# Three experts' shares spread by TensorE, and unit-matrix products in TensorE's idle time

## The diff under test

In `experts`, three rows of the opening group's shares no longer come from DRAM. After the combine weights are transposed and copied, PE multiplies a column of the unit matrix, broadcast to 128 columns, by the transposed weights, which puts one row of them into all 128 partitions of a PSUM bank; ACT copies the bank to the share buffer. This is done for rows 0 and 1 behind the opening gate products and for row 2 behind the last group's transposition. The six other rows are loaded in three pieces (1, 2 and 3 rows), each with its semaphore. POOL's wait for the early pieces goes, since only the ninth chunk waits there.

In `heads`, PE multiplies the unit matrix in bf16 by itself, 512 columns a product, into a PSUM bank that is no longer read: two products ahead of the last batch's turn of its output, and 4 (first layer) or 12 (second layer) behind the last step.

```diff
@@ -40,6 +40,7 @@
 SHIFT = 2
 FA, SA, LA, MA, VA = 5, 4, 3, 3, 3
 EPS = 1e-5
+FILL = 4, 12
 
 
 class At:
@@ -1040,6 +1041,11 @@
                 need(pe, qk_ready, min(2 * NG_ALL, qk) if t.reg is None else qk)
                 nc.tensor.transpose(ps_shiftT, neg_max[(t.k + MA - 1) % 2][:].rearrange("q a h -> q (a h)"), ident[:]).then_inc(shiftT_made, 1)
 
+            def keep_busy(n):
+
+                for _ in range(n):
+                    nc.tensor.matmul(ps_exp[:, 0, :].rearrange("s (u q) -> s u q", u=HU), identb[:], identb[:].unsqueeze(1).to_broadcast([S, HU, S]), start=True, stop=True)
+
             def turn_spread(t):
 
                 pe.wait_ge(spread_ready, t.batch(1, 0))
@@ -1076,6 +1082,9 @@
                 if nxt:
                     turn_shift(t)
                 if t.has(2, NB_ALL + 1):
+                    if t.reg is None and t.k == NB_ALL + 1:
+                        pe.wait_ge(exp_done, PAIRS * NB_ALL)
+                        keep_busy(2)
                     turn_o(t)
                 if front:
                     transpose_x(t)
@@ -1100,6 +1109,8 @@
                         pe.wait_ge(v_ready, NG_ALL)
                     for j in FRONTS.get(t.k, ()):
                         follow.pe_front(pe, Turn(None, j))
+                    if t.k == NB_ALL + 2:
+                        keep_busy(FILL[masked])
 
             def lead_emit(t):
                 if t.reg is None and t.k == lead.join + 2:
@@ -1500,8 +1511,11 @@
     ADD_C = 6
     NORM_C = (1, 3, 5)
     AHEAD = GATES
-    HEAD_ROWS = 2
-    share_head, x_stored = sem("share_head"), sem("x_stored")
+    CAST = 3
+    share_cast, share_kept = sem("share_cast"), sem("share_kept")
+    PIECES = (CAST, CAST + 1, CAST + 3, rows)
+    share_piece = {at: share_loaded[0] if to == rows else sem(f"share_piece{at}") for at, to in zip(PIECES, PIECES[1:])}
+    x_stored = sem("x_stored")
     FIRST, LAST, LOOP_FROM, LOOP_TO = -1, NMG + 1, 3, NMG - 1
 
 
@@ -1555,9 +1569,9 @@
             sp.wait_ge(cT_stored, 16 * (h + 1))
 
         store_combine(0)
-        for these, semaphore in ((slice(0, HEAD_ROWS), share_head), (slice(HEAD_ROWS, rows), share_loaded[0])):
-            sp.dma_start(share[0][:, these].rearrange("f e b t -> f (e b t)").unsqueeze(1),
-                         cT_dram[0:1, these, :, :].rearrange("g e b t -> g (e b t)").partition_broadcast(128)).then_inc(semaphore, 16)
+        for at, to in zip(PIECES, PIECES[1:]):
+            sp.dma_start(share[0][:, at:to].rearrange("f e b t -> f (e b t)").unsqueeze(1),
+                         cT_dram[0:1, at:to, :, :].rearrange("g e b t -> g (e b t)").partition_broadcast(128)).then_inc(share_piece[at], 16)
 
         def emit(t):
             if t.has(0, NMG - 2):
@@ -1607,12 +1621,7 @@
                 b = buffer(t, c)
                 if c in both:
                     if c == both[0]:
-                        if t.k == 0 and t.reg is None and row < HEAD_ROWS:
-                            pool.wait_ge(share_head, 16)
-                        else:
-                            pool.wait_ge(share_loaded[t.k % 2], t.uses(16, 1))
-                    if t.k == 0 and t.reg is None and row == HEAD_ROWS:
-                        pool.wait_ge(share_loaded[0], 16)
+                        pool.wait_ge(share_loaded[t.k % 2], t.uses(16, 1))
                     pool.wait_ge(act_ready, t.batch(C, c + 1))
                     need(pool, hidden_ready, t.batch(C, c + 1 - 2))
                     nc.gpsimd.tensor_tensor(as_group(shared_out[c % 2][:]), as_group(act_out[c % 2][:]), share[t.k % 2][:, row, :, :],
@@ -1750,16 +1759,16 @@
                 nc.vector.tensor_tensor(hidden[b][:], shared_out[c % 2][:],
                                         ps_up[:, (t.k * n_up + up_at[c]) % UPS, :], ALU.mult).then_inc(hidden_ready, 1)
             else:
-                if c == 0:
-                    if t.k == 0 and t.reg is None:
-                        dve.wait_ge(share_head, 16)
-                    else:
-                        dve.wait_ge(share_loaded[t.k % 2], t.uses(16, 1))
-                if t.k == 0 and t.reg is None and row == HEAD_ROWS:
-                    dve.wait_ge(share_loaded[0], 16)
+                of = share[t.k % 2][:, row, :, :]
+                if t.k == 0 and t.reg is None:
+                    if row < CAST:
+                        dve.wait_ge(share_kept, row + 1)
+                    elif row in share_piece:
+                        dve.wait_ge(share_piece[row], 16)
+                elif c == 0:
+                    dve.wait_ge(share_loaded[t.k % 2], t.uses(16, 1))
                 dve.wait_ge(act_ready, t.batch(C, c + 1))
-                nc.vector.tensor_tensor(as_group(hidden[b][:]), as_group(gate_of(t, c)), share[t.k % 2][:, row, :, :],
-                                        ALU.mult).then_inc(hidden_ready, 1)
+                nc.vector.tensor_tensor(as_group(hidden[b][:]), as_group(gate_of(t, c)), of, ALU.mult).then_inc(hidden_ready, 1)
 
         def take_lo(t, c, group=0):
             if c in lo_by_dve:
@@ -1846,12 +1855,20 @@
             need(act, down_done, t.batch(C, group * C + c + 1 - HB))
             nc.scalar.copy(hidden_hi[b][:], hidden[b][:]).then_inc(hi_ready, 1)
 
+        def keep_share(row):
+
+            act.wait_ge(share_cast, row + 1)
+            nc.scalar.copy(share[0][:, row, :, :], ps_cT).then_inc(share_kept, 1)
+
         for c in range(EARLY):
             squash(Turn(None, 0), c)
         keep_combine(act, 0)
         for c in range(EARLY, AHEAD):
             squash(Turn(None, 0), c)
+        keep_share(0)
+        keep_share(1)
         act_front(act, Turn(None, NMG - 1))
+        keep_share(2)
 
         def emit(t):
             now, prev = t.has(0, NMG - 1), t.has(1, NMG)
@@ -1956,6 +1973,15 @@
                 last = nc.tensor.transpose(ps_cT[:, q, :], combine[:, 2 * q:2 * q + 2].rearrange("s g e b -> s (g e b)"), ident[:])
             last.then_inc(cT_made, 1)
 
+        def spread_share(row):
+
+            pe.wait_ge(cT_ready, 1)
+            need(pe, share_kept, row)
+            for j in range(MG):
+                at = row * MG + j
+                last = nc.tensor.matmul(ps_cT[:, j, :], ident[:, at:at + 1].to_broadcast([128, 128]), combineT[:, 0, :], start=True, stop=True)
+            last.then_inc(share_cast, 1)
+
         pe.wait_ge(xl_ready, 2)
         for c in range(EARLY):
             first_products(Turn(None, FIRST), c, 1)
@@ -1963,7 +1989,10 @@
         turn_combine(0)
         for c in range(EARLY, GATES):
             first_products(Turn(None, FIRST), c, 1)
+        spread_share(0)
+        spread_share(1)
         pe_front(pe, Turn(None, NMG - 1))
+        spread_share(2)
         for c in range(GATES, LAG):
             first_products(Turn(None, FIRST), c, 1)
         pair_steps(pe, emit, FIRST + 1, LOOP_FROM, LOOP_TO, LAST)
```

## The program it belongs to

```python
x = x + _L0_attn_ref(_layernorm(x), ...)        # 16 heads of 8, 4 heads of keys
x = x + _L0_xattn_ref(_layernorm(x), ctx, ctx, ...)   # 16 heads of 8
x = x + _L0_ffn_ref(_layernorm(x), ...)         # 8 experts of 256, top 2, one shared
x = x + _L1_attn_ref(_layernorm(x), ...)        # 4 heads of 64, relative bias
x = x + _L1_xattn_ref(_layernorm(x), ctx, ctx, mask, ...)   # 16 heads of 8, masked
x = x + _L1_ffn_ref(_layernorm(x), ...)

def _moe_forward(x, router_w, w1, w2, shared_gate_up, shared_down, shared_gate_w):   # _L1_ffn_ref
    probs = jax.nn.softmax(xf @ router_w, axis=-1)
    topw, topi = jax.lax.top_k(probs, K)
    combine = jnp.zeros((n, E), dtype=probs.dtype).at[jnp.arange(n)[:, None], topi].add(topw)
    h = jax.nn.silu(jnp.einsum('nd,edf->nef', xf, w1))
    ye = jnp.einsum('nef,efd->ned', h, w2)
    routed = jnp.einsum('ne,ned->nd', combine, ye)
    gu = xf @ shared_gate_up
    gate, up = (gu[:, :F], gu[:, F:])
    shared = jax.nn.silu(gate) * up @ shared_down
    shared = jax.nn.sigmoid(xf @ shared_gate_w) * shared
    return routed + shared
```

## Where the time went without the edit

| | |
|---|---|
| median of 3 runs | 1061.87 us (1055.96 to 1066.47) |
| profiled execution | 1058.44 us |
| its span | 1056.0 us |
| mean granted clock of PE | 0.967 |
| PE busy | 916.3 us (87%) |
| DVE busy | 809.2 us (77%) |
| ACT busy | 664.1 us (63%) |
| POOL busy | 649.1 us (61%) |
| chain that ended last | PE 48%, DVE 17%, POOL 10%, issue 9%, DMA 9%, ACT 3% |

### Its profile

One profiled execution on the slowest core, in us unless ns is written; L12 is line 12 of the kernel. 1 busy time (PEld: TensorE's weight loads), 2 busy tenths in 40 slices (PEclk: granted clock), 3 DMA queues, 4 the chain that ended last, 5 costly groups with the idle time before them and its releaser, 6 DMA issues.

```text
span 1056.0 us, 33094 instructions
## 1 busy us (share of the span) xinstructions
PE 916.3 (87%) x10494; PEld 668.7 (63%) x10494; DVE 809.2 (77%) x2110; ACT 664.1 (63%) x1609; POOL 649.1 (61%) x1020
## 2 busy tenths in 40 slices
PE   3599888888988779999998889887999998678997
PEld 1366656666656668777776677664556555556885
DVE  6389978788979688888886888765777766667675
ACT  1178778777777444555666887663666666456775
POOL 8857788887776477610785785168668842324443
PEclk9999999999999789999998999998999999889999
DMA  5786568876686011332431111035555640154551
GB/s 147 166 177 138 126 135 179 194 180 142 133 198 186 12 48 59 108 92 76 114 106 47 36 29 52 12 65 132 123 119 138 151 98 4 46 195 139 200 199 30
DMA packets 81455, 119.65 MB, mean 113 GB/s; under 512 B 16720, under 2 KB 62704, under 8 KB 80288
## 3 DMA queue, kind: packets, MB, share of 16 engines
q1 hardware_dynamic: 66704, 85.24, 32.8%
q0 software_dynamic: 9472, 27.27, 9.0%
q10 hardware_dynamic: 5136, 5.31, 2.3%
HBM read 80.75 MB, written 36.18 MB: 111 GB/s over the span
## 4 chain that ended last, share of the span: by engine, by line
PE 48%; DVE 17%; POOL 10%; issue 9%; DMA 9%; ACT 3%; SPq 2%; POOLq 1%; DVEq 0%; ACTq 0%
DMA QK<-heads_shiftT 5%; PE experts_ps_gu L2498 4%; PE cross_ps_max L959 4%; DVE cross_neg_max L772 3%; PE experts_ps_gu L2500 2%; PE experts_ps_gu L2499 2%; POOL heads_rest L687 2%; POOL heads_parts L689 2%; PE cross_ps_max L969 2%; DVE heads_neg_max L772 2%; DMA heads_qk_parts<-heads_parts 2%; PE cross_ps_pv L991 2%; PE experts_ps_y L2519 2%; PE experts_ps_y L2520 2%; PE experts_ps_hT L2506 2%
## 5 line engine op out<-in xcount | busy, mean ns | idle before, releaser
L772 DVE TENSOR_REDUCE heads_neg_max<-heads_ps_max 128x8 f32<-128x1024 f32 x128 | 156.4, 1222 | 58.8 <-PE heads_ps_max L969 57.8
L843 ACT ACTIVATE heads_E<-heads_ps_exp 128x1024 f32<-128x1024 f32 x128 | 131.1, 1025 | 72.0 <-PE heads_ps_exp L973 71.0
L969 PE MATMUL heads_ps_max<-QK 48*128 48x128 bf16 x1024 | 82.3, 225 | 40.4 <-DMA QK<-heads_shiftT 22.2
L772 DVE TENSOR_REDUCE cross_neg_max<-cross_ps_max 128x8 f32<-128x1024 f32 x64 | 78.3, 1224 | 43.3 <-PE cross_ps_max L969 43.0
L969 PEld LDWEIGHTS heads_ps_max<-QK 48*128 48x128 bf16 x1024 | 60.0, 97 | 70.8 <-issue 37.9
L843 ACT ACTIVATE cross_E<-cross_ps_exp 128x1024 f32<-128x1024 f32 x64 | 65.6, 1025 | 59.2 <-PE cross_ps_exp L973 59.2
L2192 POOL DMA_INDIRECT experts_gathered<-experts_y_dram,experts_index x64 | 62.3, 973 | 65.0 <-DMA experts_y_dram<-experts_y_sb 44.8
L2414 ACT ACTIVATE experts_act_out<-experts_ps_gu 128x256 f32<-128x256 f32 x110 | 42.4, 385 | 82.0 <-PE experts_ps_gu L2500 81.7
L1623 POOL TENSOR_TENSOR experts_hidden_lo<-experts_hidden,experts_hidden_hi 128x512 fp32r<-128x512 f32 x32 | 41.5, 1297 | 71.7 <-ACT experts_hidden_hi L1847 68.4
L991 PE MATMUL heads_ps_pv<-heads_E,heads_V 128*32 128x128 f32 x2048 | 83.9, 280 | 0.8 <-issue 0.8
L2168 POOL DMA_INDIRECT experts_xs_dram<-QK,experts_index x64 | 61.8, 965 | 32.2 <-DMA experts_xs_dram<-QK,experts_index 23.5
(11 more groups left out here) (323 smaller groups left out, 3125.7 us busy)
## 6 DMA issues: line engine op xcount, KB each, us to landing
experts_share<-experts_cT_dram SPq DMA_DIRECT2D x7, 2304.0 KB, 9.3
heads_qk_parts<-heads_parts POOLq DMA_DIRECT2D x32, 384.0 KB, 5.9
QK<-heads_qk_parts SPq DMA_DIRECT2D x64, 192.0 KB
QK<-heads_qk_parts SPq DMA_DIRECT2D x64, 128.0 KB
cross_qk_parts<-cross_parts POOLq DMA_DIRECT2D x16, 384.0 KB, 4.1
QK<-cross_qk_parts SPq DMA_DIRECT2D x32, 192.0 KB
experts_xs_dram<-load_stats SPq DMA_DIRECT2D x26, 192.0 KB, 2.8
experts_xs<-experts_xs_dram SPq DMA_DIRECT2D x78, 64.0 KB, 1.9
```

Of the source, the lines that this page charges most:

```text
L772: nc.vector.tensor_reduce(neg_max[(t.k + MA) % 2][:, :, heads_of(v)], ps_max[:].rearrange("q a (h k) -> q a h k", h=HU), AX.X, ALU.max, ne ...
L843: nc.scalar.activation(E[:, :, heads_of(v), :], ps_exp[:].rearrange("k a (h q) -> k a h q", h=HU), ACT.Exp, scale=scale).then_inc(exp_done, 1)
L969: last_max = nc.tensor.matmul(ps_max[:, half, i * S:(i + 1) * S], QK[q_of][rows, 0, h, max_of], QK[q_of][rows, 1, h, max_of], start=not ma ...
```

## On the chip

New time over old: 0.9952, so close to no change.

With the change the kernel took 1053.68 us (median of 20 runs, 1048.4 to 1068.95) against 1059.75 us before (20 runs). The ratio is 0.9952, 95% interval 0.9928 to 0.9975: 0.48% faster, 5.1 us, with 2.6 to 7.6 inside the interval. That is within 1%, and clear of no change. The ratios in this document are taken over fast executions alone, and are not the quotients of the medians given beside them (here 0.9943).

What follows compares the result with a forecast made beforehand. A chain through the combine weights' DRAM broadcast was taken to bound the kernel where the change acts. Terms 4.5 + 0.6 + 0.9 = 6.0 us, so 1061.9 - 6.0 = 1055.9 us; predicted 1056 us, 8 in 10 between 1049.5 and 1062.5.

Steps and rivals of the forecast that it cites:

- The spread, forecast at 4.5 us: Opening of the last stage: PE spreads three rows, DVE reaches the third row 4.6 us earlier, little given back; 4.5 us.
- The step's smaller sizes: Last stage's opening: four products 0.66 us, ACT copy 0.59 us; rows 0, 1, 2 at 920.0, 921.3, 924.
- That the rest of the stage gives nothing back: Last stage behind 944: little of the 4.6 us is given back, as PE is busy 99.48 of 106 us.
- The twelve products behind the second attention stage, forecast at 0.6 us: Idle stretch ahead of 914: twelve products end near 913 and spare 0.6 us ahead of the transposition.
- The four products behind the first attention stage, forecast at 0.9 us: First stage's low-clock stretch: only four products stand there and DVE's waits take part; 0.9 us counted.
- The estimate of up to 4 us for the low stretch: First stage: clock 0.52 over 10 us with PE busy 9.70 us, worth up to 4 us of PE time.
- The strongest rival, 1064 us: Clock falls despite the products, gate products delayed, row 2 and last group's turn queue; 2 us added; no separate chance given.

## Looking back

### Why the prediction was right, and where it was not

The forecast was 1056 us, 6.0 us faster; measured were 1053.68 us, and 5.1 us by the ratio (2.6 to 7.6). The direction and the range held, and of the three terms of the sum (4.5 us for the spread, 0.6 and 0.9 for the unit-matrix products) one was too large, one too small, and one did not come at all. That the sum came so near is in part luck: the traces show 3.35 us and not 6.0. The absolute time came out lower than forecast although the gain was smaller, since the median of 20 runs before is 1059.75 us, 2.1 us under the 1061.87 of the first three from which the forecast was taken.

**The main cause.** The kernel is faster because the opening group of the last stage gets its first shares from PE and ACT and no longer by way of DRAM. With this part alone the kernel took 1053.58 us against 1058.08, ratio 0.9941 (0.9904 to 0.9978); with the unit-matrix products alone 1061.98 us, ratio 1.0003 (0.9972 to 1.0034). Behind the last addition of attention output the first product with a share started at 5.99 us where it had been 10.24, and the last group's ninth chunk at 129.92 where it had been 133.27: 3.35 us in one pair of traces. These 3.35 us are inside the 2.6 to 7.6 us of the times; no stage ahead of the change was found shorter, and nothing in the traces accounts for the 1.7 us between them and 5.1. Two things work together in it, and no run takes them apart: the first shares come earlier, and PE, which had stood idle for 3.40 us waiting for them, no longer falls to a granted clock of 0.50 there for some 6 us. The clock was 1.00 in those 6 us with the spread alone, and 0.50 with the kernel that has neither spread nor unit-matrix products but smaller broadcasts.

**The spread, forecast at 4.5 us: the term that was mis-sized.** The step said that DVE would reach the third row 4.6 us sooner and that little gives this back. The third product came even 5.5 us sooner, at 9.46 us behind the last addition where it had been 14.93. But the spread alone brought the first group's end (its ninth chunk) only 2.6 us forward in one profile and 1.5 in another, and the whole change 3.5. The third product was not what the group's end hangs on once it is early. The routing logits of the second sixteen batches stand in PE's order behind chunk 0's down products, these behind its low part on POOL, and this behind its high part on ACT, and DVE takes the logits before the fourth product: it stood idle for 2.78 us for them. Logits and first group's end moved by the same amount, from 17.17 to 13.68 us and from 30.47 to 26.97. The mistake was to follow DVE's next two instructions of one kind, and not the other inputs of the one behind them. The step's smaller sizes were off as well, without harm: it took 0.66 us for a row's products on PE, read from four transpositions, and they took 1.08, yet the three rows were in the share buffer 5.3, 7.2 and 9.4 us behind the last addition, where it had put them at 6.3, 7.6 and 10.3.

**Part of this was made by the change itself.** The third row's copy stands ahead of chunk 0's high part in ACT's order. With two rows spread and the third by DMA, the fourth product came 0.60 us sooner and the last chunk 0.67 us.

**A cheaper rival was not enough.** Splitting the seven-row broadcast into four, with no row spread and no unit-matrix products, also brought the third product forward, from 14.93 to 11.6 us, but the group's end by only 1.0 us, ratio 0.9985 (0.9953 to 1.0018), because the first product stayed at 10.37 us and PE ran at the low clock behind its wait.

**That the rest of the stage gives nothing back was right.** From the first group's ninth chunk to the last group's it took 102.80 us before and 102.95 with the change.

**The twelve products behind the second attention stage, forecast at 0.6 us: somewhat too small, beside the spread.** They filled PE's idle 3.63 us down to 0.66, the clock stood at 1.00 where it had been 0.50, and the transposed weights were copied 0.75 us sooner. Without any unit-matrix products the changed kernel's first group ended 0.9 us later in one profile and 2.0 us in another, where the low clock reached the spread itself (1.86 us for the eight products of a row, 1.08 with the change). The times don't resolve this: 0.9941 without them, 0.9952 with them. Without the spread no gain was measured (1.0003), and in the profile of that kernel the store to DRAM took 1.8 us longer than in the others, so what they give there stays open.

**The four products behind the first attention stage, forecast at 0.9 us: nothing.** The stretch from the first gate product behind them to the wait for the second half's logits took 18.25 us, 18.23 before. They were finished 0.72 us before that gate product, where the granted clock was 1.00 before the change too, and the idle time that mattered, 2.87 us ahead of the last group's transposition, lay behind that: the granted clock over the 10 us behind it was 0.51, 0.52 before. Twelve more products in that idle time held it at 1.00, and the stretch took 14.49 us, with the kernel at 0.9923 (0.9881 to 0.9965). The estimate of up to 4 us for the low stretch was right; it was the place of the products that gave nothing. The Trainium skill, in "TensorE: Matmul & The Clock Gate", section "What's actually happening", says that half rate is what PE has by default and that activity lifts it; the traces agree in both places, 0.50 and 0.51 behind an idle stretch and 1.00 where it was filled.

**The strongest rival, 1064 us,** needed the clock to fall under the products, which would hold up the gate products, and the third row and the last group's turn to block each other. The clock did not fall there, the gate products started 0.42 us behind the last addition as before, and the third row did queue, but for 0.6 us.

### What to carry to other kernels

A row that must stand in all partitions and is needed at once can be spread by PE from the unit matrix in 1.1 us and copied in 0.6 us, where the way over DRAM took 6 us here to the first use; the later rows can come by DMA meanwhile. When a wait is shortened, list what the next few instructions behind it need from the other engines, since the input that comes last sets the gain at the end, and not the wait that went. Work that is there to hold PE's clock belonged, in both stages of this kernel, into the last idle stretch before the work it was to speed, and its worth is read from the windows behind it.

### What the hardware showed that was not expected

The products of one spread row stand in the trace as eight instructions for four products, 1.08 us together, while four transpositions of the same shape stand as four, 0.60 to 0.66 us; the forecast had taken 0.66 us for both.

One and the same store to DRAM (128 KB) and the wait for it took 1.82 us from its issue to the next transfer's in the kernel before, and 3.60 us in the profile of the kernel with the unit products alone. The Trainium skill, in "DMA: Bandwidth & Descriptors", section "Latency and other measured facts", puts most of a transfer's fixed cost of about 2 us down to the receipt from memory; 1.82 us is near that, and no run here shows what made it 3.60.

An execution has or has not a stretch of low clock in the third group, whatever of this change it holds: the seven groups behind the first took 101.5 us without it and 102.8 to 103.0 with it. That is a quarter of the gain that was to be measured. In all eight profiles PE stood idle for the same 1.77 us in that group, waiting for DVE; behind it the clock fell to 0.50 in six of them and stayed at 1.00 in two. What decides between them no run here shows. A window of the changed kernel, and one of the kernel with more products in the first stage that had no such stretch, each with granted clock in the third column from the right:

```profile
...
965.00:975.00 10.00, 10.00 (x42) 8.05 (x41) 6.52 (x11) 7.64 (x15) 5.22 (x5) 0.89 0.36 128
...
```

```profile
...
960.00:970.00 10.00, 10.00 (x46) 7.96 (x45) 6.96 (x11) 8.00 (x15) 6.00 (x5) 1.00 0.40 141
...
```
